# Destination one-hots of an adjacency stage made on ScalarE by Square and Relu

### What does this kernel compute?

```python
# every graph layer works on the same edges
e = leaky_relu(a1[src] + a2[dst])          # attention over edges, softmax by dst
agg = segment_sum(alpha[:, :, None] * ft[src], dst, n)
...
out = segment_sum(h[src] * norm[:, None], dst, n)   # graph convolution
```

### What does the change do?

The destination one-hots leave VectorE's loop. ScalarE walks the same two loops, computes (id - destination)^2 for each of the 5 groups with Square and a bias of minus the destination, waits for these, and turns all 5 at once into one-hots by Relu(1 - square). TensorE waits for both engines.

```diff
+        minus_dst = g.sb(c, "minus_dst", [TT, EG, ES], F32)
+        apart = g.sb(c, "apart", [TT, 2, EG, TT], BF16)
...
+                dve.tensor_scalar(minus_dst[:, :, :], edge_cols[:, 1], -1.0, None, ALU.mult).then_inc(minus, 1)
...
                         for e in range(EG):
-                            dve.tensor_scalar(hot_dst[:, bass.ds(slot, 1), e].squeeze(1), node_ids16[:, bass.ds(b * TT, TT)],
-                                              edge_cols[:, 1, e, bass.ds(t, 1)], None, ALU.is_equal)
                             op = dve.tensor_scalar(hot_src[:, bass.ds(slot, 1), e].squeeze(1), node_ids16[:, :],
                                                    edge_cols[:, 0, e, bass.ds(t, 1)], None, ALU.is_equal)
...
+                act.wait_ge(minus, 1)
+                act.wait_ge(vec, 12)
+                act.wait_ge(ranged, 16)
                 with act.Fori(0, NT) as b:
+                    lo = act.value_load(loop_row[0:1, bass.ds(b * 3, 1)], min_val=0, max_val=ES * NT - 1)
+                    hi = act.value_load(loop_row[0:1, bass.ds(b * 3 + 1, 1)], min_val=1, max_val=ES * NT)
+                    shift = act.value_load(loop_row[0:1, bass.ds(b * 3 + 2, 1)], min_val=-ES * NT, max_val=ES)
+                    with act.Fori(lo, hi) as i:
+                        t = nc.s_assert_within(act.snap(i + shift), 0, ES - 1)
+                        slot = act.snap(i % SLOTS)
+                        for e in range(EG):
+                            op = act.activation(apart[:, bass.ds(slot, 1), e].squeeze(1), node_ids16[:, bass.ds(b * TT, TT)], ACT.Square,
+                                                bias=minus_dst[:, e, bass.ds(t, 1)])
+                        op.then_inc(apart_s, 1)
+                        act.wait_ge(apart_s, i + 1)
+                        act.wait_ge(used, i + 1)
+                        act.activation(hot_dst[:, bass.ds(slot, 1)].squeeze(1), apart[:, bass.ds(slot, 1)].squeeze(1), ACT.Relu,
+                                       bias=g.ones[0:TT, 0:1], scale=-1.0).then_inc(hots_dst, 1)
                     act.wait_ge(counted, b + 1)
...
                         pe.wait_ge(hots, i + 1)
+                        pe.wait_ge(hots_dst, i + 1)
```

More of the change, by code:

```diff
@@ L108, in stage_adjacency @@
         hots = g.sem("adj_onehots")
+        hots_dst = g.sem("adj_dst_onehots")
+        apart_s = g.sem("adj_apart")
+        minus = g.sem("adj_minus_dst")
         used = g.sem("adj_onehots_used")
```

### What did one profiled run look like?

One profiled execution on the slowest core, in us unless ns is written; L12 is line 12 of the kernel. 1 busy time (PEld: TensorE's weight loads), 2 busy tenths in 40 slices (PEclk: granted clock), 3 DMA queues, 4 the chain that ended last, 5 costly groups with the idle time before them and its releaser, 6 DMA issues. The chain is left out here.

```text
span 3987.4 us, 38215 instructions
## 1 busy us (share of the span) xinstructions
PE 3244.5 (81%) x12873; PEld 2301.4 (58%) x12874; DVE 2144.8 (54%) x2790; ACT 995.9 (25%) x1393; POOL 404.0 (10%) x172
## 2 busy tenths in 40 slices
PE   6886699846566658899999786999999976799995
PEld 4555466523232324454777654666666672799995
DVE  7884599529999961301365444545554545142423
ACT  1112011116555621100111222323223223221210
POOL 0000000004444410000000101000000010211110
PEclk9998899978888878899999798999999987899997
DMA  1000211020000000000100000000000010211101
GB/s 42 0 0 33 80 49 47 22 93 25 26 33 28 13 0 24 24 0 13 31 22 13 24 0 26 0 12 12 12 1 12 0 24 9 65 55 35 60 18 39
DMA packets 99914, 102.40 MB, mean 26 GB/s; under 512 B 18478, under 2 KB 88324, under 8 KB 99604
## 3 DMA queue, kind: packets, MB, share of 16 engines
q1 hardware_dynamic: 99853, 101.60, 7.8%
HBM read 91.28 MB, written 10.31 MB: 25 GB/s over the span
## 5 line engine op out<-in xcount | busy, mean ns | idle before, releaser
L813 PE MATMUL bank<-gat_ring,ft_one 125*128 125x418 f32 x720 | 334.4, 623 | 216.0 <-DVE gat_ring L774 215.8
L813 PEld LDWEIGHTS bank<-gat_ring,ft_one 125*128 125x128 f32 x720 | 161.1, 232 | 384.4 <-DVE gat_ring L774 219.6
L1786 PE MATMUL bank<-att_prob,att_v 125*128 125x418 f32 x720 | 285.9, 513 | 2.7 <-ACT att_raw L1844 2.7
L1899 DVE TENSOR_REDUCE att_top<-bank 125x1 f32<-125x418 f32 x360 | 203.4, 589 | 143.8 <-PE bank L1758 139.1
L2133 PE MATMUL bank<-exp_hid_hl,exp_w 128*128 128x418 f32 (+1 forms) x1296 | 256.4, 360 | 28.5 <-DVE exp_hid_hl L2229 14.8
L2133 PEld LDWEIGHTS bank<-exp_hid_hl,exp_w 128*128 128x128 f32 x1296 | 250.0, 194 | 34.9 <-issue 31.0
L1851 ACT ACTIVATE att_prob<-bank 125x418 f32<-125x418 f32 x360 | 162.6, 521 | 419.2 <-PE bank L1776 419.0
L685 POOL TENSOR_TENSOR gat_ring<-gat_ring,counts_T 125x1250 f32<-125x1250 f32 x72 | 226.9, 3152 | 273.3 <-ACT gat_ring L719 273.3
L2234 DVE TENSOR_TENSOR x_T<-x_T,bank 128x418 f32<-128x418 f32 x144 | 76.1, 584 | 326.7 <-PE bank L2133 326.7
L763 DVE SCALAR_TENSOR_TENSOR gat_ring<-u_wide,a_cols,gat_ring 125x1250 f32<-125x1250 f32 x120 | 226.1, 1897 | 40.0 <-ACT gat_ring L701 40.0
L253 PE MATMUL bank<-y_T,hot_dst 125*125 x1125 | 215.8, 345 | 36.0 <-DVE y_T L201 32.0
(11 more groups left out here) (347 smaller groups left out, 5424.5 us busy)
## 6 DMA issues: line engine op xcount, KB each, us to landing
y_T<-in_L_ffn_w_dram SPq DMA_DIRECT2D x16, 1152.0 KB, 5.5
a_wide<-a_rows_dram SPq DMA_DIRECT2D x12, 610.4 KB
u_wide<-uv_rows_dram SPq DMA_DIRECT2D x12, 610.4 KB
v_wide<-uv_rows_dram SPq DMA_DIRECT2D x12, 610.4 KB
counts_T<-in_L_mix_w_qkv_dram SPq DMA_DIRECT2D x18, 384.0 KB, 4.3
mix_w<-in_L_mix_W_qkv_dram SPq DMA_DIRECT2D x18, 384.0 KB, 3.5
att_w<-in_L_ffn_qkv_w_dram SPq DMA_DIRECT2D x18, 384.0 KB, 4.3
counts_dram<-counts_T SPq DMA_DIRECT2D x1, 6103.5 KB
```

The lines of the kernel that those rows point to most:

```text
L813: op = pe.matmul(ps[3 * h + n][:, 0:w], ft_one[:, h, j], ring[:, i % SLOTS, c0:c0 + w], start=(j == 0), stop=(j == NT - 1))
L1786: op = pe.matmul(ps[n][:, 0:wd], v[:, j, h:h + 2], prob[:, i % 2, c0:c0 + wd], start=(j == 0), stop=(j == NT - 1))
L1899: dve.tensor_reduce(top[:, s % MC // NC, s % NC:s % NC + 1], ps[6 + s % 2][0:TT, 0:wd], AX_X, ALU.max).then_inc(reduced, 1)
```

### How long did it take before?

| | before |
|---|---|
| time, median of 3 runs | 3989.12 us (3982.88 to 3990.17) |
| span of the profiled execution | 3987.4 us |
| TensorE busy, share of the span | 3244.5 us, 81% |
| VectorE busy | 2144.8 us, 54% |
| ScalarE busy | 995.9 us, 25% |
| TensorE's granted clock, 60 to 300 us | 1.00 of full speed |

### Did it help?

New time over old: 1.0203, so slower.

| | before | after |
|---|---|---|
| time, median | 3989.64 us (3982.88 to 3997.06, 4 runs) | 4070.36 us (4069.46 to 4072.92, 4 runs) |
| span of the profiled execution | 3987.4 us | 4071.2 us |
| VectorE busy | 2144.8 us | 2089.2 us |
| ScalarE busy | 995.9 us | 1258.0 us |

The kernel became slower: ratio 1.0203, 95% interval [1.0189, 1.0218], 80.7 us by the medians. The prediction had the direction and 38 us of the 80.7, with a range that ended at 4062.

What follows compares the result with a forecast made beforehand. The prediction put ScalarE's pass at about 3.2 us, just under VectorE's old pace, and the cost in the order at block changes: 47 us lost less 9 gained, 38 more, so 4027 us, range 3997 to 4062.

Steps and rivals of the forecast that it cites:

- the order at the block changes: Adjacency stage: ScalarE makes one-hots only after the old block's mask, so TensorE starts late; 5.2 us at 9 changes, 47 us.
- VectorE loses 94.1 us of work and no longer paces: One-hot passes: destination one-hots, 94.1 us, leave VectorE, which mostly set the pace; up to 0.58 us a pass can be gained.
- The load is repeated in every pass: ScalarE's inner loop: the table load of 1.28 us, once per trip of the old loop, is expected in every pass.
- A pass takes ScalarE 3.2 us: One-hot passes: about 1.9 us arithmetic plus the load; gains 0.14 us in some 48 steady passes, 7 us.
- A block's first matmul comes 5.2 us later: Block changes: first matmul near 116.3 us instead of 111.66, plus about 0.5 for loop bounds; 47 us over 9 changes.
- The sum: Whole kernel: 47 us lost at block changes less 9 gained in the passes, 38 us more.
- a gain of 9: One-hot passes: 7 us gained in the steady passes and 2 us at the third passes.
- The other side: Strongest way to a faster kernel or a draw: no repeated load; chances 0.09 faster, 0.16 within 0.2%.
- the second case: One-hot passes: no repeated load but the slower arithmetic on ScalarE; a draw near 3990 us.
- the first case: No repeated load, ScalarE pass 1.5 us: block changes lose 27 us, TensorE at 2.76 gains 28 and 10; 3978 us.

### Why was the prediction wrong?

Main cause of the 80.7 us: ScalarE became the engine that sets the pace, at 3.81 us a pass, because its table is loaded again in every one of the 75 passes. With one tiny function ahead of the loops, and thus one load, the kernel took 4014.8 us instead of 4070.4: 55.6 us back. The second cause is the lost lead: the engine that makes the one-hots is now also the one that writes a block's tail, so nothing is ready when TensorE starts a block. With one pass made ahead as well the kernel took 3981.1 us, 33.7 less again. With the lead alone put back, and copies of nearly the same length in place of the loads, it took 4043.3: 27.1 us back.

The forecast had this the other way round: the order at the block changes was to cost 47 us, and the load was to hide under VectorE's old pace. By place it looks right, as 54.7 of the lost microseconds stand at the block changes. But while ScalarE sets the pace, a lead only takes away its wait for a block's last pass: 38.4 us in the ten blocks of the change, and 3.8 us with the lead put back and the copies in place of the loads.

- *VectorE loses 94.1 us of work and no longer paces.* Right that it no longer paces. Its busy time fell by only 55.6 us (2144.8 to 2089.2), as each destination one-hot had overlapped the source one-hot behind it. It bought nothing in the change: VectorE waits 192.7 us for TensorE.
- *The load is repeated in every pass.* Right: 75 loads, 96.2 us. What showed it beforehand were the 10 loads of 1.283 us in the old loop, one per trip.
- *A pass takes ScalarE 3.2 us, just under VectorE's old 3.34, and so gains a little.* This is the step that failed. It took 3.81 us. The arithmetic was put at 1.9 us, by proportion from a mask of 1250 elements in 1.35 us with a little added for the start: five Squares 1.0, Relu 0.7, wait 0.2. It measured 2.5: Squares 1.56, Relu 0.82, wait 0.11. A Square of 125 elements takes 388 ns and the Relu of 625 takes 818: 430 ns for 500 more elements, 0.86 ns each, so some 280 ns of each are fixed (an estimate, which takes the fixed part to be the same in both). The 0.2 us for a Square left some 65 ns for the fixed part, and five small instructions have it five times, less what their overlap hides: they start 0.29 us apart (1.56 less 0.388, over 4), not 0.2. The Trainium skill, "ScalarE: Activation LUTs", section "What ACT_TABLE_LOAD costs", gives 280 ns and 0.833 ns an element for a bias read by pointer, with back-to-back instructions overlapping by about 93 ns. Worked out from it, an estimate of 384 ns for a Square alone and 291 ns in a row, and the trace agrees (388 and 293). The miss in the arithmetic, 0.6 us in each of the 68 passes from the first block's copies to the last's, is 41 us, nearly all of the 42.7 by which the forecast was short.
- *A block's first matmul comes 5.2 us later, at 9 block changes.* Right in kind, a little small: at one change 10.13 less 3.95 is 6.2 us, and the nine add up to 54.7 us and not 47. Some 0.6 us a change is the same miss, since the first Squares and Relu stand in this stretch; another 0.47 passes between the end of that Relu (134.44) and the first matmul (134.91), which the sum had put at nothing.
- *The sum.* From the first block's copies, which start at 48.28 us in both traces, to the last block's (311.84 and 394.37) the change lost 82.5 us: 54.7 at the block changes, so 27.8 in the passes, where a gain of 9 had been forecast.
- *The other side, an unrepeated load and a ScalarE pass of 1.5 us, 3978 us; with the slower arithmetic a draw near 3990.* With the load taken out of the loops a pass took ScalarE 2.43 us, so the second case is the nearer one, and the kernel was at 4014.8. It lost 43.3 us at the nine changes against the kernel before (TensorE started 8.85 us after the copies, not 3.95), where the first case counts 27, without the 0.5 us for the loop's bounds that the forecast has. And it gained some 13 us in the passes, not 38: at the change shown TensorE's first two passes took 6.99 us and not 5.52, and later ones 2.87 us each and not 2.76.

### What carries over to other kernels?

Work moved to an idle engine is paid at that engine's price for many small instructions and for what its loop drags along: look for a per-trip table load in the loop that is there, and take the fixed part of an instruction from two rows of different length, not from one by proportion. Then ask what the receiving engine does at the borders of the loop: if it also finishes the old block, it can make nothing ahead for the new one. Both were curable here, a function ahead of the loop and a walk shifted by one pass, and then the move was worth 0.16% (ratio 0.9984).

### What did the runs show of the hardware?

- In these traces a table load does not overlap its neighbours, and a copy does. The load of 1.283 us cost 1.38 us a pass (3.81 against 2.43); a copy of 1.17 us in its place cost 1.02 (3.45 against 2.43).
- After a load the next function began 1.30 us after the load's start (130.65 to 131.95), and before the Squares of all 75 passes there are 0.9 us of idle time in sum. A switch between two sets of functions took no longer: far behind this stage the kernel before has a loop that loads a table for Sigmoid and another for Exp in every trip, and there a Sigmoid ended at 2234.05 us, the load began at 2234.06 and the Exp at 2235.36. The Trainium skill, "ScalarE: Activation LUTs", section "What ACT_TABLE_LOAD costs", puts a drain of about 1380 ns beside the load's 1283 for a switch to a different set. No such gap stands in these rows, and here the measurement decides.
- One load ahead of the loops, for a Relu, served Copy, Square and Relu through the whole stage: the run with that load has no other in these loops.
- After 6.04 us without a matmul, in the change, TensorE's granted clock was 0.50 for 4.1 us (134.90 to 139.00). After 4.78 us, with the table loaded once, and after 5.25, with VectorE held at the block changes, it was 0.50 for 2.8 us. At the block change of the kernel before, where no pause was over 1.43 us, it was 1.00, and the two passes took 5.52 us. Where TensorE sets the pace, as with the table loaded once, this slow start (6.99 us for two passes) lies on the path; its part of the time was not run by itself. With one pass made ahead the second pass of a block waits some 2.07 us, and the clock behind that wait was 0.60 in one block and 1.00 in the next.
